# Pre-norm attention and feed-forward on one core: tiles 0 and 1 of the next sequence's scores between the two halves of the first feed-forward layer, with query banks, row moves, roots and the second bias reordered

**Profiler page.** One profiled execution on the slowest core, in us unless ns is written; L12 is line 12 of the kernel. 1 busy time (PEld: TensorE's weight loads), 2 busy tenths in 40 slices (PEclk: granted clock), 3 DMA queues, 4 the chain that ended last, 5 costly groups with the idle time before them and its releaser, 6 DMA issues.

```text
span 1685.2 us, 21104 instructions
## 1 busy us (share of the span) xinstructions
PE 1494.7 (89%) x7709; PEld 1262.6 (75%) x7709; DVE 1114.0 (66%) x1576; ACT 881.3 (52%) x1238; POOL 1110.6 (66%) x1161
## 2 busy tenths in 40 slices
PE   6788998889988898998889988899888979988997
PEld 4677777777777776877777777778777768777876
DVE  6766675666767567676676756667675676755745
ACT  3665563645646455464555636456464554635433
POOL 3666766766758576676667667667675766756744
PEclk8999999999999999999989999999999999999999
DMA  5524516254251544506344152442515435052230
GB/s 174 108 63 76 125 24 100 77 81 120 47 118 37 91 110 67 128 13 100 94 75 125 24 98 79 76 125 44 115 43 92 110 64 129 15 97 72 51 75 26
DMA packets 107939, 138.50 MB, mean 82 GB/s; under 512 B 11822, under 2 KB 95164, under 8 KB 107836
## 3 DMA queue, kind: packets, MB, share of 16 engines
q1 hardware_dynamic: 107808, 137.15, 39.0%
q10 hardware_dynamic: 28, 0.01, 0.0%
HBM read 37.49 MB, written 16.78 MB: 32 GB/s over the span
## 4 chain that ended last, share of the span: by engine, by line
PE 37%; DVE 24%; ACT 12%; POOL 11%; SPq 6%; DMA 6%; issue 4%; DVEq 0%; POOLq 0%; ACTq 0%
PE ps L969 14%; PE ps L944 10%; DVE probs L751 9%; DVE probs L749 6%; DMA probs<-g 5%; SPq L296 4%; POOL rstd L391 3%; PE ps L992 3%; PE ps L1043 3%; POOL kl L376 3%; PE ps L1044 3%; POOL nmr L394 3%; DVE nmax L707 2%; DVE probs L720 2%; SPq L306 2%
## 5 line engine op out<-in xcount | busy, mean ns | idle before, releaser
L384 POOL TENSOR_TENSOR probs<-probs 128x512 fp32r<-128x512 f32 x256 | 325.9, 1294 | 166.4 <-ACT probs L503 164.8
L1043 PE MATMUL ps<-sgn,probs 128*128 128x256 f32 x1024 | 279.0, 307 | 83.2 <-DVE ys L759 79.4
L1043 PEld LDWEIGHTS ps<-sgn,probs 128*128 128x128 f32 x1024 | 217.0, 212 | 97.2 <-DVE ys L759 89.3
L969 PE MATMUL ps<-probs,xnh 128*128 128x512 f32 x1024 | 284.9, 392 | 4.0 <-ACT probs L503 4.0
L1044 PE MATMUL ps<-sgn,probs 128*128 128x256 f32 x1024 | 272.9, 301 | 0.0
L715 DVE STREAM_TRANSPOSE probs<-probs 128x1024 f32<-128x1024 f32 x128 | 158.9, 1242 | 170.6 <-DMA probs<-g 170.4
L503 ACT ACTIVATE probs<-probs 128x1024 fp32r<-128x1024 f32 x128 | 135.4, 1058 | 255.5 <-DVE probs L715 255.5
L497 ACT ACTIVATE g<-ps,nmax 128x1024 f32<-128x1024 f32 x128 | 142.4, 1113 | 193.5 <-DVE nmax L707 193.4
L538 ACT ACTIVATE g<-ps,cols,alpha 128x512 f32<-128x512 f32 x256 | 184.8, 773 | 77.7 <-PE ps L1030 59.0
L969 PEld LDWEIGHTS ps<-probs,xnh 128*128 128x128 f32 x1024 | 190.5, 189 | 42.9 <-issue 4.8
L1044 PEld LDWEIGHTS ps<-sgn,probs 128*128 128x128 f32 x1024 | 216.8, 212 | 0.9
(11 more groups left out here) (114 smaller groups left out, 2767.0 us busy)
## 6 DMA issues: line engine op xcount, KB each, us to landing
probs<-g SPq DMA_DIRECT2D x512, 128.0 KB, 3.4
xrow<-in_L_attn_x_dram SPq DMA_DIRECT2D x32, 512.0 KB, 8.4
xin<-in_L_attn_x_dram SPq DMA_DIRECT2D x32, 512.0 KB, 8.5
out_dram<-xin SPq DMA_DIRECT2D x31, 512.0 KB, 4.7
regrouped_rows<-xn SPq DMA_DIRECT2D x120, 128.0 KB, 4.9
w1s<-in_L_ffn_w_dram SPq DMA_DIRECT2D x1, 1024.0 KB, 10.6
w2s<-in_L_ffn_w_dram SPq DMA_DIRECT2D x1, 1024.0 KB, 12.2
mask_bc<-mask_dram SPq DMA_DIRECT2D x1, 512.0 KB, 8.2
```

Of the source, the lines that this page charges most:

```text
L384: pool.tensor_tensor(ptl(q)[:, half(n)], pt(q)[:, half(n)], pth(q)[:, half(n)].bitcast(F32), ALU.subtract).then_inc(ptl_set, 1)
L969: last = pe.matmul(ps[:, PV_BANK + c, :], xv[:, j, tile(c)], probs[:, lo, first:first + TH, tile(j)], start=k == 0, stop=k == len(parts) - 1)
L1043: pe.matmul(bank, probs[:, 0, r, tile(j)], sgn2[:, j, :], start=j == 0, stop=False)
```

**Old kernel.**

| | before |
|---|---|
| device time, median of 3 runs | 1689.43 us (1686.38 to 1689.51) |
| profiled execution, device time | 1686.97 us |
| profiled execution, span | 1685.2 us |
| mean granted TensorE clock | 0.955 |
| busy: TensorE matmul, weight load | 1494.7 us (89%), 1262.6 us (75%) |
| busy: VectorE, ScalarE, GpSimd | 1114.0 us (66%), 881.3 us (52%), 1110.6 us (66%) |
| DMA | 138.50 MB, mean 82 GB/s |

**Task.**

```python
# attention
Q = n @ Wq.T + bq;  K = n @ Wk.T + bk;  V = n @ Wv.T + bv        # n = layernorm(x)
scores = (Q @ K.T) / sqrt(D) * gaussian_mask                      # mask over the keys
x = x + softmax(scores) @ V @ Wo.T + bo
# feed-forward with sign weights
h = gelu(layernorm(x) @ (alpha1 * sign(w1)).T + b1)               # alpha1: mean |w1| of a row
x = x + h @ (alpha2 * sign(w2)).T + b2
```

**Patch.** TensorE computes scores of the next sequence's tile 0 before the transposes of half 1 (`turn_rows_ffn(b, 1)`) and tile 1 right after them, ahead of the first layer's pairs 4 to 7; those pairs use banks 4 to 7. Rows 2 and 3 of the second layer no longer lie together: scores of tile 3 come between them. From the second sequence on the four query groups use four banks (4, 5, 0, 1). SyncE issues the row moves of the sequence after next behind all four moves of probabilities. GpSimd computes the reciprocal roots for two tiles at a time, both roots of half 0 before the keys' low parts, and adds `b2` to three tiles before the second layer's rows and to the others between them. ScalarE, VectorE and the waits follow. The diff is without the renaming of `rstd_attention` to `root_attention` and most unchanged lines.

```diff
@@ -133,7 +133,7 @@
         ps = ctx.enter_context(nc.psum_tensor("ps", [P, 8, HALF], F32))
         QO_BANK, PV_BANK = 4, 6
-        PAIR_BANK = (2, 0, 2, 4, 2, 4, 2, 4)
+        PAIR_BANK = (2, 0, 2, 4, 4, 6, 4, 6)
         x_loaded = [[sem(f"x_loaded{s}_{n}") for n in range(N2)] for s in range(X_SLOTS)]
@@ -171,6 +171,10 @@
         block = ctx.enter_context(nc.Block())
+        def q_bank(b, k):
+            return QO_BANK + k % 2 if b == 0 or k < 2 else k - 2
         def slot(s):
@@ -339,8 +343,9 @@
                     for q in range(TH):
                         regroup_probs(b + 1, q)
-                        if q > 0 and q <= N2 and b + 2 < B:
-                            regroup_rows(b + 2, q - 1)
+                    if b + 2 < B:
+                        for n in range(N2):
+                            regroup_rows(b + 2, n)
             store(B - 1, 0, slice(0, TH), TH)
             store(B - 1, 1, slice(TH, T - 1), T - 1)
@@ -384,15 +382,23 @@
                                        pth(q)[:, half(n)].bitcast(F32), ALU.subtract).then_inc(ptl_set, 1)
-            def rstd_ffn(b, q):
-                pool.wait_ge(aggr2, T * b + q + 1)
-                pool.tensor_tensor(ve2[:, q:q + 1], mv2[:, q, 1:2], eps[:, q:q + 1], ALU.add).then_inc(vareps2, 1)
-                pool.wait_ge(vareps2, T * b + q + 1)
-                pool.tensor_tensor(rstd2[:, q:q + 1], ve2[:, q:q + 1], mhalf[:, q:q + 1],
-                                   ALU.pow).then_inc(rstd2_set, 1)
-                pool.wait_ge(rstd2_set, T * b + q + 1)
-                pool.tensor_scalar(nmr2[:, q:q + 1], mv2[:, q, 0:1], rstd2[:, q:q + 1], -1.0,
-                                   ALU.mult, ALU.mult).then_inc(nmr2_set, 1)
+            def root_ffn(b, m):
+                pair = slice(2 * m, 2 * m + 2)
+                pool.wait_ge(aggr2, T * b + 2 * m + 2)
+                pool.tensor_tensor(ve2[:, pair], mv2[:, pair, 1], eps[:, pair], ALU.add).then_inc(vareps2, 1)
+                pool.wait_ge(vareps2, T // 2 * b + m + 1)
+                pool.tensor_tensor(rstd2[:, pair], ve2[:, pair], mhalf[:, pair], ALU.pow).then_inc(rstd2_set, 1)
+                pool.wait_ge(rstd2_set, T // 2 * b + m + 1)
+                for q in range(2 * m, 2 * m + 2):
+                    pool.tensor_scalar(nmr2[:, q:q + 1], mv2[:, q, 0:1], rstd2[:, q:q + 1], -1.0,
+                                       ALU.mult, ALU.mult).then_inc(nmr2_set, 1)
             def add_bias(b, tiles):
@@ -401,24 +407,23 @@
                     pool.tensor_tensor(xin[s][:, t, :], xin[s][:, t, :], bias_bc[:], ALU.add).then_inc(xbias_added, 1)
-            def add_b2(b):
+            def add_b2(b, tiles):
                 s = b % X_SLOTS
-                pool.wait_ge(xn2_set, T * (b + 1))
-                for t in range(T):
+                for t in tiles:
+                    pool.wait_ge(xn2_set, T * b + t + 1)
                     pool.tensor_tensor(xin[s][:, t, :], xin[s][:, t, :], b2_bc[:], ALU.add).then_inc(b2_added, 1)
             def add_ffn(b, r):
                 s = b % X_SLOTS
-                if r == 0:
-                    pool.wait_ge(b2_added, T * (b + 1))
+                pool.wait_ge(b2_added, T * b + r + 1)
                 pool.wait_ge(ffn_scaled, T * b + r + 1)
                 pool.tensor_tensor(xin[s][:, r, :], xin[s][:, r, :], ys[:, r % 2, :], ALU.add).then_inc(y_set, 1)
...
@@ -431,26 +436,25 @@
                 lo_probs(b, 5)
                 lo_probs(b, 6)
-                rstd_ffn(b, 0)
-                rstd_ffn(b, 1)
+                lo_probs(b, 7)
+                root_ffn(b, 0)
+                root_ffn(b, 1)
                 if more:
                     split_keys(b + 1, 0)
-                rstd_ffn(b, 2)
-                rstd_ffn(b, 3)
-                lo_probs(b, 7)
-                if more:
                     split_keys(b + 1, 1)
                 if b + 2 < B:
-                    rstd_attention(b + 2)
-                for q in tiles_of(1):
-                    rstd_ffn(b, q)
+                    root_attention(b + 2)
+                root_ffn(b, 2)
+                root_ffn(b, 3)
                 if more:
                     lo_values(b + 1)
-                add_b2(b)
+                add_b2(b, range(0, 3))
                 for r in range(T):
                     add_ffn(b, r)
-                    if more and r in (1, 3, 4):
-                        lo_probs(b + 1, (1, 3, 4).index(r))
+                    if r + 3 < T:
+                        add_b2(b, range(r + 3, r + 4))
+                    if more and r in (2, 3, 5):
+                        lo_probs(b + 1, (2, 3, 5).index(r))
             for b in range(B):
@@ -474,7 +478,7 @@
                     n, m = divmod(k, C)
                     act.wait_ge(q_summed, QG * b + k + 1)
-                    act.activation(qh[:, m, half(n)], ps[:, QO_BANK + k % 2, :], ACT.Identity,
+                    act.activation(qh[:, m, half(n)], ps[:, q_bank(b, k), :], ACT.Identity,
                                    bias=ccol[:, m:m + 1]).then_inc(qh_set, 1)
@@ -608,21 +612,17 @@
                     signs2(range(2, 4))
                 exponentials(b, 7)
+                hi_outputs(b, 0)
                 if more:
                     hi_queries(b + 1, range(0, 1))
                 hi_probs(b, 6)
                 if more:
-                    hi_queries(b + 1, range(1, 2))
-                hi_outputs(b, 0)
-                if more:
-                    hi_queries(b + 1, range(2, QG))
+                    hi_queries(b + 1, range(1, QG))
                 hi_probs(b, 7)
                 if more:
                     hi_keys(b + 1, 0)
-                normalize_ffn(b, range(0, 2))
-                if more:
                     hi_keys(b + 1, 1)
-                normalize_ffn(b, range(2, 4))
+                normalize_ffn(b, range(0, 4))
                 hi_rows_ffn(b, 0)
                 load_table(b, ACT.Gelu)
@@ -632,23 +632,22 @@
                 gelu_pairs(b, range(1, 2))
                 normalize_ffn(b, range(6, 8))
-                gelu_pairs(b, range(2, 3))
+                gelu_pairs(b, range(2, 4))
+                if more:
+                    hi_values(b + 1, range(2, QG))
                 hi_rows_ffn(b, 1)
-                gelu_pairs(b, range(3, 4))
-                if more:
-                    hi_values(b + 1, range(2, QG))
                 gelu_pairs(b, range(4, J))
                 if not more:
...
                 load_table(b, ACT.Exp)
                 exponentials(b + 1, 0)
+                exponentials(b + 1, 1)
                 if b + 2 < B:
                     normalize_attention(b + 2, tiles_of(0))
-                exponentials(b + 1, 1)
+                exponentials(b + 1, 2)
                 if b + 2 < B:
                     normalize_attention(b + 2, tiles_of(1))
                 hi_probs(b + 1, 0)
-                exponentials(b + 1, 2)
                 hi_probs(b + 1, 1)
                 exponentials(b + 1, 3)
@@ -697,7 +696,7 @@
                     n, m = divmod(k, C)
                     dve.wait_ge(qh_set, QG * b + k + 1)
-                    dve.scalar_tensor_tensor(out=ql[:, m, half(n)], in0=ps[:, QO_BANK + k % 2, :],
+                    dve.scalar_tensor_tensor(out=ql[:, m, half(n)], in0=ps[:, q_bank(b, k), :],
                                              scalar=ccol[:, m:m + 1],
                                              in1=qh[:, m, half(n)].bitcast(F32), op0=ALU.add,
@@ -833,10 +832,9 @@
             def batch(b, more):
+                row_max(b, 4)
                 if more:
                     turn_rows(b + 1, 0)
-                row_max(b, 4)
-                if more:
                     turn_rows(b + 1, 1)
                     lo_rows(b + 1, 0)
@@ -851,11 +849,9 @@
                 row_max(b, 7)
                 turn_probs(b, 6)
-                if more:
-                    lo_queries(b + 1, range(0, 2))
                 lo_outputs(b, 0)
                 if more:
-                    lo_queries(b + 1, range(2, 3))
+                    lo_queries(b + 1, range(0, 3))
                 turn_probs(b, 7)
                 if more:
@@ -866,34 +862,34 @@
                     aggregate_attention(b + 2)
                 lo_rows_ffn(b, 0)
+                if b + 2 < B:
+                    center_attention(b + 2)
                 lo_outputs(b, 1)
                 invert_sums(b, 1)
                 for q in tiles_of(1):
                     add_attention(b, q)
-                if b + 2 < B:
-                    center_attention(b + 2)
                 split_pair(b, 0)
                 split_pair(b, 1)
+                split_pair(b, 2)
                 lo_rows_ffn(b, 1)
-                split_pair(b, 2)
                 split_pair(b, 3)
                 if more:
                     row_max(b + 1, 0)
+                    row_max(b + 1, 1)
                 for k in range(4, J):
                     split_pair(b, k)
...
                         scale_outputs(b, r, more)
```

(68 more changed lines are left out.)

**After the run.** Faster: a run takes 5.2% less time than it did.

The changed kernel takes 1600.59 us (median of 4 runs, 1594.74 to 1605.67) against 1688.83 us for the kernel before: a ratio of 0.948, 95% interval 0.944 to 0.952. The forecast was 1581 us, in a range of 1548 to 1628 us.

What follows compares the result with a forecast made beforehand. The prediction took TensorE to bound the loop, busy 89% of the span, with its idle time and half-speed stretches to win. Its terms -60 - 28 - 10 - 35 + 25 = -108 us led from 1689.4 to 1581 us, range 1548 to 1628 us.

Steps and rivals of the forecast that it cites:

- waits for scaled second-layer rows: TensorE's waits for scaled second-layer rows: about 60 of 79.4 us go with exponentials earlier and the row moves last.
- waits for half 1's normalized rows: TensorE before half 1's transposes: a 2.7 us score tile hides the 2.2 us wait, so about 28 of 60.9 us go.
- waits for half 0's normalized rows: TensorE before half 0's transposes: these waits stay, since the keys' low part (2.92 us) now lies behind both roots.
- waits for the queries' low parts: TensorE's waits for the queries' low parts: four query banks remove most of the 12 us, entered as -10 us.
- matmuls at half speed: TensorE over the whole span: with fewer waits, 35 us of the 76 us of lost clock come back.
- new waits: +25 us: tile 2's scores on tile 0's exponential, pair 4 on rows behind two Gelu pairs, and later row moves.
- b2 was said to hold up the exponentials: Moving b2's additions out of the splits' stretch shortens VectorE work that would hold the earlier exponentials; no size of its own.
- The forecast's way to the other side: Late row moves hold VectorE before tile 5's maximum, clock stays low: 6 us wait replaces 5 us, about 1700 us; slower 0.06.

**Why the forecast of a clear gain was right, and which of its terms were off.**

The forecast was 1581 us, in a range of 1548 to 1628 us; the kernel took 1600.6 us, a ratio of 0.948. The forecast took the waits that the trace of the kernel before showed, added an estimate for new ones, and gave half of the lost clock back. Term by term, from the profiles of the two kernels:

| term | forecast | measured in the two traces |
|---|---|---|
| waits for scaled second-layer rows | -60 us | 79.4 to 10.1: -69 us |
| waits for half 1's normalized rows | -28 us | 35.3 to 2.9: -32 us |
| waits for half 0's normalized rows | 0 | 25.6 to 44.5: +19 us |
| waits for the queries' low parts | -10 us | 12.1 to 0.3: -12 us |
| matmuls at half speed | -35 us | busy time 1494.7 to 1466.4: -28 us |
| new waits | +25 us | fifth pair 2.4 to 26.6, weighted sum 4.0 to 9.4, scores on exponentials and Gelu 8.4: +38 us |

The measured terms come to -85 us, the spans to -91 us; the rest are small waits. The forecast came out 20 us too low mainly because it put the growth of half 0's wait at nothing, 19 us off, and the new waits at 25 us, 13 us off; the waits for scaled rows, which gave 9 us more than forecast, made up for a part.

**The main cause is the place of the row moves in SyncE's order.** With them moved behind the probabilities and nothing else changed, the kernel before went from 1686.7 to 1620.4 us. With them put back and all else of the change kept, the changed kernel went from 1600.6 to 1682.9 us. The forecast named this part only next to the earlier scores and exponentials, gave the two together 60 us and did not say which carries it. The new order of scores and exponentials alone gave only 25 us (1662.0 us) and left 66.3 us of the 79.4 us of waits. Priced by issue time alone, 2.4 us a sequence for the four issues ahead of tile 2's probabilities, the moves' place would be worth 36 us; it was worth 66 us. That the joint 60 us came near the measured 69 us is in part luck, as the row moves carry most of it: alone they took 45 us from these waits, the new order alone 13 us.

**What the issue time misses are the transfers themselves.** Eight small DMAs in the places of the row moves, with the same issue time and almost no bytes, cost 25 us; the real ones cost 82 us. Tile 2's probabilities were there 2.2 to 3.1 us after their last issue behind the small DMAs, and 4.9 to 7.2 us behind 512 KB of row moves. The Trainium skill, "DMA: Bandwidth & Descriptors", section "Queues, rings and completion order", states that on each DMA engine the descriptors of a queue are consumed in ring order; the landing times agree, as all these moves are issued by SyncE, and moves issued behind a tile's did not delay it. Whether the bytes or the number of packets set the delay was not tried.

**The late data have two users.** With the row moves in between, the trace showed the scaling of row 4 on VectorE behind the transpose of tile 2's probabilities, which waited for their DMA. With rows 4 and 5 scaled first and the row moves still in between, that wait went and the time did not change: 1682.95 us, with 77.9 us of waits in front of the weighted sum. That sum needs tile 3's probabilities, which are late behind row moves of their own. The wait that a trace shows is the first user in order, not the only one.

**Half 0's wait for normalized rows grew, and the forecast had it at nothing.** The forecast said that half 1's transposes hide behind a score tile, which they do, and that half 0's wait stays because the keys' low part (2.9 us) now lies behind both roots; it gave that order no price. The wait went from 1.7 to 3.0 us a sequence, 19 us in all. Two parts of the change add to it. With roots and keys as before but four query banks it was 2.3 us; with the new roots but two query banks 2.4 us; with both as before 1.7 us. With roots and keys as before the kernel took 1583.4 us, so this order costs 14 us. With the keys' first part ahead of the roots and of the low part of tile 7's probabilities the wait went almost whole, and the kernel took 1547.8 us.

**The clock came back about as estimated.** In the sequence read, a granted clock of 0.69 over 11 us, between the two levels of 1.2 and 2.4 GHz, followed the 4.0 us wait for row 6; in the changed kernel that wait is 0.57 us and the clock stays at 1.00. The Trainium skill, "TensorE: Matmul & The Clock Gate", section "Part 1: The HAM clock gate", describes a clock that is low when TensorE has been idle and is released by activity; the windows agree. What is left there stands behind the 3.1 us wait for half 0's rows, where the window shows 0.83 over 10 us. The forecast reckoned the loss as the span times what the mean clock lacks, 76 us, and half of it back. By that measure 76 us became 29 us, which is more than half; TensorE's busy time, which is what the kernel gets back, fell by 28 us. Of the new kernel's own runs the two slower ones show a clock of 0.976 to 0.977 against 0.982, so a difference of that size between two kernels says little.

**b2 was said to hold up the exponentials, and hardly does.** GpSimd's additions stretched VectorE's work in the split (casts from 0.69 to 1.05 and 1.23 us, a subtraction from 1.23 to 1.65 us), but for two pairs only, and with b2 back ahead of the rows the kernel took 1603.6 us, which cannot be told from 1600.6 us.

**Four query banks gave about what was expected, partly by luck.** With two banks the kernel took 1609.4 us, 9 to 12 us more. The 12 us of waits for the queries' low parts went, but 8 us came back as the longer wait for half 0's rows; 7 us less busy time made up for it.

**The forecast's way to the other side did not come.** It said that late row moves would hold VectorE ahead of tile 5's maximum. They do hold VectorE, 25.4 us in all and 2.2 us at most, against 3.3 us before, but TensorE's wait for exponentials ahead of the scores is the same with them late and with them put back, 4.9 and 4.8 us.

**What to carry to other kernels.**

Put the transfers that something waits for ahead of those with slack in a queue's program order, and price the wrong order by issue time plus the transfer time of the bytes ahead: here 25 us of 82 us was issue time. Before you reorder an engine around a late datum, list all its users: if the next one needs it too, the wait only moves. A wait that is taken away ahead of another wait is partly given back there: the query banks lost 8 of 12 us in this way. Look also for long instructions of another stage ahead of the one that TensorE waits for: with the keys' low part moved up, 3.0 us of wait a sequence went almost whole.

**What was not expected of the hardware.**

A set of four 128 KB moves landed about 3 us later (median over 14 sequences; 2.1 to 2.5 us in the one shown) with four other 128 KB moves just ahead of it, though each set had begun to be issued 2.6 us after the one before. Four 128 KB moves just behind it did not delay a set. Taking 44.5 us of waits for normalized rows from TensorE gave 50 us, though another wait grew by 9.5 us, since TensorE's busy time fell by 12.5 us with them; taking 20.5 us of shorter waits (1.5 us each but one, ahead of the fifth pair) gave about 8 to 10 us, and there busy time rose by 7.7 us. Why it rose there was not tried; the mean granted clock of that profile, 0.976, is one that runs of the changed kernel show too (0.976 to 0.982), so the difference between the two cases is not a finding.
